# Two hardware loops over rounds, one in the attention stage and one in the state-space stage, written out as straight code

**Trace summary.** One profiled execution on the slowest core, in us unless ns is written; L12 is line 12 of the kernel. 1 busy time (PEld: TensorE's weight loads), 2 busy tenths in 40 slices (PEclk: granted clock), 3 DMA queues, 4 the chain that ended last, 5 costly groups with the idle time before them and its releaser, 6 DMA issues. The chain is left out here.

```text
span 3164.7 us, 33536 instructions
## 1 busy us (share of the span) xinstructions
PE 2481.2 (78%) x9976; PEld 1178.2 (37%) x9976; DVE 1904.0 (60%) x3089; ACT 1250.9 (40%) x2028; POOL 1385.0 (44%) x795
## 2 busy tenths in 40 slices
PE   5888889898459999956778677686877445999994
PEld 3334344333225555532223222222322123555552
DVE  3777788777243322220789888898988964322224
ACT  1354445555232222222565565555646323222220
POOL 2112222211225555521576665756667622555552
PEclk7899999999669999978889899899988765999997
DMA  4422233330162111122130422314033016311114
GB/s 87 61 40 41 42 50 41 54 48 8 55 241 107 44 44 44 44 89 68 47 104 17 110 59 62 83 43 110 23 82 77 24 60 236 116 44 44 44 44 176
DMA packets 139892, 222.39 MB, mean 70 GB/s; under 512 B 19940, under 2 KB 102756, under 8 KB 135620
## 3 DMA queue, kind: packets, MB, share of 16 engines
q1 hardware_dynamic: 119816, 178.58, 22.1%
q0 software_dynamic: 13632, 37.24, 3.8%
q10 hardware_dynamic: 6272, 4.46, 0.4%
HBM read 117.20 MB, written 44.04 MB: 51 GB/s over the span
## 5 line engine op out<-in xcount | busy, mean ns | idle before, releaser
L1078 DVE TENSOR_TENSOR_SCAN mamba_state<-mamba_decay,mamba_drive 128x512 f32<-128x512 f32 x512 | 596.6, 1206 | 188.6 <-PEq L63 90.3
L926 POOL TENSOR_TENSOR mamba_drive<-mamba_dtx,mamba_b_bc 128x2048 f32<-128x2048 f32 x128 | 579.3, 4530 | 257.9 <-DVE mamba_state L1078 239.9
L1744 PE MATMUL moe_h<-moe_w_all,moe_xs_t 128*128 x1136 | 539.2, 597 | 12.2 <-SPq L1650 12.2
L1005 ACT ACTIVATE mamba_decay<-mamba_dt,mamba_a_neg 128x512 f32<-128x512 f32 x512 | 350.3, 689 | 387.5 <-DVE mamba_state L1078 387.1
L456 DVE TENSOR_REDUCE att_negmax<-att_ring 128x1 f32<-128x512 f32 x512 | 347.8, 687 | 130.5 <-PE att_ring L584 117.5
L404 ACT ACTIVATE att_probs<-att_st 128x512 f32<-128x512 f32 x512 | 289.0, 598 | 235.8 <-PE att_st L609 132.6
L1158 PE MATMUL mamba_ya<-mamba_state,mamba_fold 128*64 128x512 f32 x1024 | 290.9, 698 | 98.1 <-DVE mamba_state L1085 91.6
L1674 POOL TENSOR_TENSOR moe_hid<-moe_up,moe_sil 128x512 f32<-128x512 f32 x142 | 179.0, 1261 | 344.0 <-issue 315.4
L1085 DVE TENSOR_TENSOR mamba_state<-mamba_state,mamba_cb 128x1024 f32<-128x1024 f32 x256 | 304.5, 1194 | 2.8 <-PE mamba_cb L1151 2.7
L1761 PE MATMUL moe_opx<-moe_w_all,moe_hid_t 128*128 x1136 | 282.2, 391 | 2.2 <-ACT moe_hid_t L1694 2.2
L609 PE MATMUL att_st<-att_q,att_k 98*128 98x512 bf16 x512 | 207.9, 410 | 71.7 <-ACT att_probs L404 38.5
(11 more groups left out here) (251 smaller groups left out, 3333.1 us busy)
## 6 DMA issues: line engine op xcount, KB each, us to landing
moe_w_all<-in_w_all SPq DMA_DIRECT2D x16, 1536.0 KB, 14.3
mamba_dt<-mamba_padded SPq DMA_DIRECT2D x32, 512.0 KB, 7.0
mamba_dtx<-mamba_expert_rows SPq DMA_DIRECT2D x32, 512.0 KB, 8.6
mamba_b_bc<-b_rows SPq DMA_DIRECT2D x128, 128.0 KB, 2.9
att_q<-att_part SPq DMA_DIRECT2D x96, 128.0 KB, 4.3
att_k<-att_part SPq DMA_DIRECT2D x96, 128.0 KB, 4.8
moe_b_all<-in_b_all SPq DMA_DIRECT2D x16, 640.0 KB, 15.3
moe_x_rows<-x_rows SPq DMA_DIRECT2D x8, 1024.0 KB, 9.4
```

Of the source, the lines that this page charges most:

```text
L926: nc.gpsimd.tensor_tensor(drive[:, m % 2, :, :], unit_of(source["dtx2"], m), over_blocks(b_bc[:, p % 2, :]), ALU.mult).then_inc(t["drive_r ...
L1005: nc.scalar.activation(decay[:, k % 2, :], source["dt2"][:, m % 2, i, :], ACT.Exp, scale=a_neg[:, m % 2, i, m // 2 % NP:m // 2 % NP + 1]). ...
L1078: nc.vector.tensor_tensor_scan(state[:, n % NSLOT, i, :], decay[:, k % 2, :], drive[:, n % 2, i, :], 0.0, ALU.mult, ALU.add).then_inc(t["s ...
L1744: last = nc.tensor.matmul(out[:, i % 2, :], xs_t[:, i % 2, c, :], w_all[:, bass.ds(e * WE + at + c * HID, HID)], start=(c == 0), stop=(c = ...
```

**Starting point.**

| | before |
|---|---|
| time, median of three | 3160.64 us (3157.23 to 3161.75) |
| the profiled execution: its time | 3166.48 us |
| its span | 3164.7 us |
| its instructions | 33536 |
| PE busy | 2481.2 us (78%) |
| DVE busy | 1904.0 us (60%) |
| ACT busy | 1250.9 us (40%) |
| POOL busy | 1385.0 us (44%) |
| mean granted TensorE clock | 0.89 |
| phases of the attention loop, first product of each | 188.96, 281.40, 378.38, 470.57 us |
| phases of the state-space loop, first scan of each | 1646.88, 1782.66, 1923.77, 2058.11 us |

**Computes.**

```python
x = L0_attn_x                                        # 8 sequences x 512 tokens x 256 channels, float32
x = x + 0.5 * _L0_ffn_ref(_layernorm(x), ...)        # spectral product
x = x + _L0_attn_ref(_layernorm(x), ...)             # 16 heads, post-norm
x = x + 0.5 * _L0_ffn_ref(_layernorm(x), ...)
x = x + 0.5 * _L1_ffn_ref(_layernorm(x), ...)        # 8 experts, top 2
x = x + _L1_attn_ref(_layernorm(x), ...)             # state-space scan, 512 channels x 16 states
x = x + 0.5 * _L1_ffn_ref(_layernorm(x), ...)
return x
```

**Modification.** Both loops become Python loops: the body is emitted twice, with constant addresses in place of the counter's. Instructions, their order on each engine, buffers, semaphores and barriers are otherwise as before.

```diff
         phase(even, odd, ahead_row=2 * S)
-        with nc.Fori(0, (NB - 4) // 2) as r:
+        for r in range((NB - 4) // 2):
             phase(odd, even, ahead_row=r * (2 * S) + 3 * S, last_row=r * (2 * S))
             phase(even, odd, ahead_row=r * (2 * S) + 4 * S, last_row=r * (2 * S) + S)
...
         phase(even, odd, ahead_row=2)
-        with nc.Fori(0, (NB - 4) // 2) as r:
+        for r in range((NB - 4) // 2):
             phase(odd, even, ahead_row=r * 2 + 3, last_row=r * 2)
             phase(even, odd, ahead_row=r * 2 + 4, last_row=r * 2 + 1)
```

**Forecast.** PE was taken to pace attention and DVE the state-space phases, between barriers. Savings of 4.05 + 0.25 + 1.75 + 0.2 = 6.25 us, plus 1 us for long phases, made 7.2 us: 3153.4 us, range 3148 to 3159.

**Outcome.** Run time stayed within half a per cent, down by 0.26%.

| | before | after |
|---|---|---|
| time, median | 3160.15 us (3152.05 to 3165.03, 8 runs) | 3151.02 us (3147.62 to 3153.58, 8 runs) |
| span of the profiled execution | 3164.7 us | 3151.8 us |
| instructions | 33536 | 33416 |
| four middle attention phases, first product to first product | 373.98 us | 368.05 us |
| four middle state-space phases, first scan to first scan | 547.08 us | 544.87 us |

The ratio is 0.9974, with a 95% interval of 0.9962 to 0.9986: the change saves 8.2 us, with 4.4 to 12.0 us as the interval. The two profiled executions lie 12.9 us apart, more than the ratio gives, so their difference is not the gain.

The account below looks back on a forecast made before the run.

Parts of the forecast that it names:

- The jump in attention, 4.05 us: Attention loop's jump back: PE idles 8.22 us there against 4.14 and 4.17 inside a round; removing it saves about 4.05 us.
- The exit from the attention loop, 0.25 us: Boundary where the attention loop is left: PE idles 4.41 us against 4.14 and 4.17 inside a round; 0.25 us saved.
- The state-space loop, 1.75 us for the jump and 0.2 for the exit: State-space boundaries: DVE loses 3.25 us at the jump, about 1.75 left after the late phase recovers some; exit 0.2 us.
- One us added for the long phases ahead of the jumps: Phases before both jumps, 0.6 and 2.0 us longer beyond idle time, mostly put down to clock drift; 1 us counted as gain.
- The way to slower, waits for straight code at every boundary: Eight former loop phases: engines wait for never-run instructions, about 6 x 4 us, 3184 us; chance of slower 0.08.

**Why the prediction was right, and where its sum was wrong.**

It forecast 3153.4 us (3148 to 3159), a gain of 7.2 us; 3151.02 us were measured, a gain of 8.2 us (4.4 to 12.0) by the ratio. The main cause is that the attention loop's jump back makes TensorE wait for code: its branch lasted 3.88 us where the other engines' took 45 to 72 ns, code packets moved in that wait, and PE idled 8.22 us at that boundary, 3.94 once the code was straight. With the attention loop alone written out the kernel saved 5.7 us (2.8 to 8.8).

- **The jump in attention, 4.05 us.** Right: 8.22 less 3.94 is 4.28. With the loop shifted by a phase, the wait (8.08 us) moved to the new boundary, and with each round in a loop of its own that runs once, which has no jump, it was gone and the kernel took 0.9977 of before's time (0.9967 to 0.9987), as straight code. The jump costs so much because of the length of the loop's body: with a body of one phase instead of two, TensorE's branches lasted at most 0.22 us and no code was fetched. That PE loses such a wait for good is borne out, not proved: straight code with a pause of 3.05 us at that boundary took 0.9986 of before's time, where straight code took 0.9974, 3.8 us less, and the intervals overlap.
- **The exit from the attention loop, 0.25 us.** Small and a little more: 4.41 us became 3.95, and the two boundaries inside the rounds lost 0.2 us each. All four boundaries together gave 5.1 us of idle time, against 4.3 predicted.
- **The state-space loop, 1.75 us for the jump and 0.2 for the exit.** This step did not show in the time. DVE's idle time at the boundary with the jump went as forecast, 5.48 us to 2.25. But with that loop alone written out the time was 1.0003 of before's (0.9994 to 1.0012), 3158.43 us: at most 1.9 us gained, and perhaps none. In that kernel the phase ahead of the jump's place became 3.21 us shorter and the one behind it 0.77 us longer, so the jump's own cost was some 2.4 us, an estimate from these two; the forecast took 1.5 us off for what ScalarE and GpSimd regain behind the wait, where this gives 0.8. What the forecast missed is that a phase's length also hangs on TensorE's clock. Where it fell to 1.2 GHz ahead of the projections, DVE was held up and a phase took about 137.9 us and not 135 to 136. In the kernel before that happened to one of the four phases, in the kernel with only that loop straight two of them, and the second took back 2.1 us. Over all profiles the four middle phases took 546.8 us on average in four kernels with the loop (547.08, 546.58, 548.33, 545.18) and 546.3 in four without (544.87, 546.77, 547.21, 546.48): 0.5 us. DVE was held up in 3 of 16 phases with the loop and in 7 of 16 without; whether that is chance stays open.
- **One us added for the long phases ahead of the jumps.** The phases ahead of the jumps were longer than their neighbours by more than the idle time. I called that drift of the clock, and so it was no ground for a gain. In state space the long phase was there without the loop as well: 137.90 us with that loop alone written out. The us added had nothing behind it, though it brought the sum closer to the measurement.
- **The way to slower, waits for straight code at every boundary.** It did not come. The boundaries behind the eight former loop phases of the kernel after show 3.93 to 4.00 and 2.22 to 2.25 us, and no code packet moved in the 4.1 us from the one that had the jump.

That the sum of 7.2 us came so near to the 8.2 measured is in part luck: it held 1 us with nothing behind it and 1.95 us for a loop that gave nothing clear when written out alone. The rest of the 8.2 us above the 5.1 us of attention's idle time is not settled; the interval (4.4 to 12.0 us) would allow that there is none. The last phases of attention, untouched by the change, took 5.7 us less in the profiled execution of after, at a higher granted clock (0.83 against 0.51 in the first 10 us of one phase). In the profiles the slow form came in the three kernels with the long jump and in none of the five without, but one profile of each does not show how often it comes, or by what.

**What to carry to other kernels.**

Look in the trace for the branch that closes a hardware loop, on every engine, and for a wait behind it that ends by "issue". If the branch takes microseconds on the engine that paces the next work, with code packets moving meanwhile, the body is likely longer than that engine holds, and writing the loop out wins about that time per jump. A body of half the length also brought TensorE's branch down to 0.22 us here, with PE idle for 4.57 us at the boundary against 8.22 with the long body and 3.94 in straight code. Idle time of the engine that sets the pace is partly given back where others can go ahead meanwhile, and a gain of one or two us can vanish in where the TensorE clock falls, so time the two loops apart.

**What the runs showed of the hardware that was not expected.**

- A jump back over 2064 products and weight loads took TensorE 3.5 to 3.9 us in three kernels. Over 1032 of them, the attention loop with a body of one phase, it took at most 0.22 us, with no code fetched in the loop's second to fourth round; over 1152, the state-space loop, 0.24 us. The Trainium skill, "Advanced Engine Details and Errata", section "Control Flow Timing", gives about 108 ns for a compare-and-branch. The measurement differs: the other engines' took 45 to 72 ns at attention's jump, and TensorE's took 67 to 79 where it was not taken.
- DVE's own branch at the state-space jump took 77 ns, and yet its first scan came 3.2 us late with "issue" as the cause. Where each round stood in a loop that runs once, with no jump back, it came after 2.46 us of idle time instead of 5.48, so the jump brings it on. A fetch of its code behind the branch would do that (two code packets moved from 1920.5 to 1924.6 us, and one at the same place of the kernel with attention alone written out, where the idle time was 5.21 us), but no run isolates it.
- After two pauses of the same length, 3.94 and 3.92 us, TensorE ran the first 10 us of the same phase at 0.51 and at 0.83 of its full clock.
